# A two-layer graph network on one core: edges sorted by source in four runs instead of one

**Profiler page.** How to read it: one execution, slowest core, us unless ns; L and a number is a source line. 1 busy time by engine, 2 the same in 40 slices (tenths; PEclk the granted TensorE clock), 3 DMA queues, 4 the chain that set the end, 5 groups by cost and what they waited for, 6 DMA issues and landing times. The chain is left out here.

```text
span 5502.1 us, 122372 instructions
## 1 busy us (share of the span) xinstructions
PE 3873.8 (70%) x29142; PEld 3479.3 (63%) x29143; DVE 3460.9 (63%) x13278; ACT 2318.1 (42%) x5463; POOL 3456.9 (63%) x3537
## 2 busy tenths in 40 slices
PE   1105777877777777777699977777777777777772
PEld 1104666767776666667699766666666666666662
DVE  8996555555555555555688676565666666666657
ACT  3424555555555555555577532222222222222221
POOL 4604777777777777777100047777777777777771
PEclk9557888888889889888899878888888888888875
DMA  5002222222222222222688522222222222222242
GB/s 179 0 0 68 61 62 62 62 61 62 62 62 62 62 62 62 61 62 60 197 266 266 151 55 54 54 54 54 54 54 54 54 54 54 54 54 54 54 49 33
DMA packets 675814, 404.54 MB, mean 74 GB/s; under 512 B 541975, under 2 KB 561985, under 8 KB 675380
## 3 DMA queue, kind: packets, MB, share of 16 engines
q1 hardware_dynamic: 565668, 177.98, 15.2%
q0 software_dynamic: 110096, 225.97, 15.0%
HBM read 280.28 MB, written 139.81 MB: 76 GB/s over the span
## 5 line engine op out<-in xcount | busy, mean ns | idle before, releaser
L666 POOL DMA_INDIRECT messages<-msg,place x1708 | 1655.8, 969 | 756.5 <-issue 504.2
L979 POOL DMA_INDIRECT xg<-x_nodes,source x1708 | 1626.5, 952 | 530.2 <-issue 513.0
L1070 PE MATMUL ps_l<-xg,ewT 128*128 128x129 f32 x3416 | 597.2, 327 | 581.7 <-DMA xg<-x_nodes,source 554.9
L1070 PEld LDWEIGHTS ps_l<-xg,ewT 128*128 128x128 f32 x3416 | 500.6, 224 | 683.9 <-issue 683.7
L1112 ACT COPY ewT<-ps_ewT 128x512 f32<-128x512 f32 x427 | 249.9, 585 | 1540.4 <-PE ps_ewT L1060 1532.7
L611 PE MATMUL ps_filter<-weights,act 128*128 128x128 f32 x3416 | 549.2, 309 | 464.3 <-DVE act L560 461.0
L611 PEld LDWEIGHTS ps_filter<-weights,act 128*128 128x128 f32 x3416 | 457.4, 208 | 590.7 <-DVE act L560 588.9
L1051 PE MATMUL ps_w<-ident,meta_l 128*128 128x128 f32 x3416 | 758.2, 350 | 8.8 <-DVE other L1007 8.8
L1051 PEld LDWEIGHTS ps_w<-ident,meta_l 128*128 128x128 f32 x3416 | 668.9, 243 | 48.3 <-DVE other L1007 9.2
L553 DVE TENSOR_TENSOR place<-outside,meta 128x4 int32<-128x4 f32 x427 | 73.7, 173 | 903.9 <-DMA messages<-msg,place 903.4
L592 PE MATMUL ps_pre<-filtT,w 128*128 128x128 f32 x3416 | 589.6, 327 | 0.0
(11 more groups left out here) (262 smaller groups left out, 6695.2 us busy)
## 6 DMA issues: line engine op xcount, KB each, us to landing
msg_in<-messages SPq DMA_DIRECT2D x451, 258.0 KB, 3.2
messages<-msg,place POOLq DMA_INDIRECT x1708
xg<-x_nodes,source POOLq DMA_INDIRECT x1708
f_ones<-filters_by_dst SPq DMA_DIRECT2D x854, 20.0 KB
filters_by_dst<-in_edge_attr SPq DMA_DIRECT2D x1, 16160.0 KB, 61.8
meta<-meta_by_dst SPq DMA_DIRECT2D x854, 4.0 KB
meta_l<-meta_by_dst SPq DMA_DIRECT2D x854, 4.0 KB
x_nodes<-in_x SPq DMA_DIRECT2D x4, 832.0 KB, 11.6
```

Of the source, the lines that this page charges most:

```text
L666: pool.indirect_dma_start(t.messages, bass.IndirectOffsetOnAxis(ap=place[u][:, k:k + 1], axis=0), msg[u][:, k, :], None).then_inc(scattere ...
L979: pool.indirect_dma_start(xg[u][:, k, 0:D], None, t.x1_dram, bass.IndirectOffsetOnAxis(ap=source[u][:, k:k + 1], axis=0)).then_inc(gathere ...
L1070: last = nc.tensor.matmul(ps_sum[b][:, at:at + MSG], share[b][:, k, :], xg[u][:, k, :], start=(k % K == 0), stop=(k % K == K - 1))
```

**Starting point.**

| what | value |
|---|---|
| median of 3 runs | 5506.2 us (5500.84 to 5516.22) |
| the profiled execution, its span | 5503.7 us, 5502.1 us |
| busy: TensorE, VectorE, ScalarE, GpSimd | 3873.8, 3460.9, 2318.1, 3456.9 us |
| sums by src: first and last matmul | 2659.1, 3108.1 us |
| there, 2750 to 3050 us: TensorE busy, granted clock | 290.6 of 300 us, 1.0 |
| a load of msg_in: size, median from issue to landing | 258.0 KB, 3.2 us |
| gathers of the attention: first and last start | 3226.4, 5372.2 us |

**Reference program.**

```python
h = x @ W_in2f
Wij = (ssp(f_ij @ W_f1 + b_f1) @ W_f2 + b_f2) * rcut_ij[:, None]
x_ij = h[idx_j] * Wij                                  # idx_j = dst
agg = segment_sum(x_ij, idx_i, num_segments=6250)      # idx_i = src
x1 = layernorm(x + ssp(agg @ W_o1 + b_o1) @ W_o2 + b_o2)
alpha = exp(w - segment_max(w, dst)[dst]); alpha = alpha / segment_sum(alpha, dst)[dst]
agg = normalize(segment_sum(alpha[:, None] * x1[src], dst))
out = layernorm(x1 + layer(normalize(0.5 * (x1 @ W_self + b_self + agg @ W_nb + b_nb))))
```

**Modification.** The columns of edges are cut into four runs of 256, 512, 384 and 464 (128 edges to a column), consecutive in the order by dst. Each run is sorted by src block apart and has its own region of the message array. The tiles of src blocks are turned by TensorE, so that ranks come from a matmul with a triangle and not from scans; the prologue ranks the first run, the others are ranked in between the message steps. In these, some buffers become single and some operations cover two steps. The sums run as before behind all scatters, now in pairs of windows with three load buffers for pairs (before: eight for windows) and two PSUM buffers (before: four). GpSimd's share of the split of h falls from four operations to two; ScalarE takes the others. Attention is unchanged but for names.

```diff
+PHASE_COLS = (256, 512, 384, 464)
+GAP = G4
+UNITS = 12
+def phase_units(q):
+    most = (P * PHASE_COLS[q] - NBLK) // G4 + NBLK
+    return -(-most // UNITS) * UNITS
-NW4 = windows(G4, 1)
+UNIT0 = tuple(sum(phase_units(k) for k in range(q)) for q in range(PHASES + 1))
+NSUM = UNIT0[PHASES]
...
+def rank_in_tile(nc, t, out, b, mask, base16):
+    nc.tensor.matmul(out, t.before16[:, :], mask, start=True, stop=False, skip_group_check=True)
+    return nc.tensor.matmul(out, t.pick[:, bass.ds(b, 1)].to_broadcast([ROWS2, P]), base16, start=False, stop=True, skip_group_check=True)
...
 # prologue, vector
-            rank_buckets(nc, dve, t, hi_src[:, :], base["src"], pos[:, :], [fell[:, :].bitcast(U16), hi_next[:, :].bitcast(U16)],
-                         [next_i[:, :].bitcast(F32), hi_i[:, :].bitcast(F32)], rank_step)
+            for b in range(NBU):
+                dve.wait_ge(rank_made, b + 1)
+                wait(dve, rank_ok, b)
+                dve.sem_inc(t.ticks, 1)
+                v.copy_predicated(pos[:, :], masks[:, b, :].bitcast(U16), ps_r[b % 2][:, 0:C0]).then_inc(rank_ok, 1)
...
 # prologue, gpsimd: the split of h
-                g.tensor_copy(part(0), hq).then_inc(pool_h, 1)
-                g.tensor_tensor(rest[:, :, :], hq, part(0), ALU.subtract).then_inc(pool_h, 1)
-                g.tensor_copy(part(1), rest[:, :, :]).then_inc(pool_h, 1)
-                g.tensor_tensor(part(2), rest[:, :, :], part(1), ALU.subtract).then_inc(pool_h, 1)
+                g.tensor_tensor(hq, hq, t.h3[:, rows, 0, :], ALU.subtract).then_inc(rest_ok, 1)
+                g.tensor_tensor(t.h3[:, rows, 2, :], h[:, rows, :], t.h3[:, rows, 1, :], ALU.subtract).then_inc(part2_ok, 1)
...
 # messages: ranks and counts of runs 1 to 3, by rounds of eight steps
+RANK = {1: (0, 7, 8), 2: (7, 14, 8), 3: (14, 27, 4)}
+COUNT = {2: (0, 7), 3: (7, 14)}
+            def at7():
+                ranked(1)
+                places(2)
+                tables(0)
+                tables(1)
...
-        ps_pre, ps_filter, ps_hdst = ([ps(f"{x}{u}", [P, STEP, P]) for u in range(2)] for x in ("ps_pre", "ps_filter", "ps_hdst"))
+        ps_pre, ps_filter, ps_hdst = [ps(f"ps_pre{u}", [P, STEP, P]) for u in range(2)], ps("ps_filter", [P, STEP, P]), ps("ps_hdst", [P, STEP, P])
...
 # sum_messages
-        msg = [sb(f"msg_in{u}", [P, STEP, MSG]) for u in range(BODY)]
+        self.msg = [sb(f"msg_in{r}", [P, 2, STEP, MSG]) for r in range(3)]
-        ps_sum = [ctx.enter_context(nc.psum_tensor(f"ps_sum{u}", [P, 4 * P], F32)) for u in range(B)]
+        self.ps = [ctx.enter_context(nc.psum_tensor(f"ps_sum{r}_{where}", [P, 4 * P], F32)) for r in range(2)]
+def load_pair(nc, sp, t, z, k, x, unit0):
+    wait(sp, z.made, PAIRS * k + (x - 2))
+    rows = load_rows(nc, sp, t.regs_src, 0, UNITS * k + (2 * x + unit0), 2, REGION[PHASES] - G4)
+    for d in range(2):
+        sp.dma_start(z.msg[x % 3][:, d, :, :].rearrange("p k d -> p (k d)"),
+                     t.messages[bass.ds(rows[d], G4), :].rearrange("(p k) d -> p (k d)", p=P)).then_inc(z.loaded[x % 3], 16)
+def total_pair(nc, pe, z, k, x):
+    pe.wait_ge(z.member_ok, PAIRS * k + (x + 1))
+    pe.wait_ge(z.member_act_ok, 2 * PAIRS * k + (2 * x + 2))
+    wait(pe, z.added, 2 * PAIRS * k + (2 * x - 2))
+    for d in range(2):
+        for c in range(STEP):
+            last = nc.tensor.matmul(z.ps[x % 2][:, d * P:d * P + D], z.member[x % 2][:, d, c, :], z.msg[x % 3][:, d, c, 0:D], start=(c == 0), stop=(c == STEP - 1))
+    last.then_inc(z.made, 1)
...
 # sum_messages: order of the stages of pair x on VectorE
-            steps(dve, NW4, (4, add), (0, locate), (1, classify))
+                    pair_step(k, x, N, (2, add), (0, locate), (0, classify))
```

More of the change, by code:

```diff
@@ L16 @@
 NBU = NBLK + 1
+NBX = 58
 PAD_NODE = NBLK * P
@@ L20 @@
 STEP = 4
+PHASE_COLS = (256, 512, 384, 464)
+PHASES = len(PHASE_COLS)
+COL0 = tuple(sum(PHASE_COLS[:q]) for q in range(PHASES + 1))
+WIDE = max(PHASE_COLS)
+GAP = G4
+GROUPS = -(-COLS // P)
+LAST = COLS - (GROUPS - 1) * P
+GROUP0 = tuple(c // P for c in COL0[:PHASES]) + (GROUPS,)
+ROWS2 = 64 + NBU
+MID = 56
+REGION = tuple(P * COL0[q] + GAP * q for q in range(PHASES + 1))
+SPARE = REGION[PHASES]
+UNITS = 12
 def windows(rows, unit):
@@ L113, in window_tables @@
     chain.then(v.scalar_tensor_tensor(s2[:, :], g[:, :], float(rows), s[:, :], ALU.mult, ALU.add))
-    chain.then(v.tensor_scalar(s[:, :], s2[:, :], float(ET - rows), None, ALU.min))
+    chain.then(v.tensor_scalar(s[:, :], s2[:, :], float(last_row), float(first_row), ALU.min, ALU.add))
     chain.then(v.tensor_scalar(pad[:, :], wb[:, :], NBLK - 0.5, -FAR, ALU.is_gt, ALU.mult))
@@ L160, in prologue @@
[L160 to L166, removed]
@@ new lines, in prologue @@
+        ps_r = [ps_rank, ps_tot[0]]
+        hiT16 = ps_rank[:, :].bitcast(BF16)
+        loaded = {k: sem(f"loaded_{k}") for k in ("x", "dst", "win", "weights", "tables", "src0", "src", "rest")}
+        fall_in, fall_out, meta_stored, zero_stored = (sem(k) for k in ("fall_in", "fall_out", "meta_stored", "zero_stored"))
+        cleared, consts, pool_step, fell_ready, flag_made, flag_ok, ordered = (sem(k) for k in ("cleared", "consts", "pool_step", "fell_ready", "flag_made", "flag_ok", "ordered"))
@@ L178, in _ @@
[L178 to L196, removed]
@@ new lines, in _ @@
+            sp.dma_start(src_i[:, 0:GROUP0[1], :], full_groups(a["src"], 0, GROUP0[1])).then_inc(loaded["src0"], 16)
+            for b in range(0, XB, QUADS):
+                end = min(b + QUADS, XB)
+                sp.dma_start(x[:, b:end, :], a["x"][b * P:end * P, :].rearrange("(b p) d -> p b d", p=P)).then_inc(loaded["x"], 16)
+                if b == 0:
+                    sp.dma_start(t.weights[:, 0, :], a["W_in2f"]).then_inc(loaded["win"], 16)
+            sp.wait_ge(cleared, 3)
+            sp.dma_start(src_i[:, GROUP0[1]:FULL, :], full_groups(a["src"], GROUP0[1], FULL)).then_inc(loaded["src"], 16)
@@ new lines, in _, with split @@
+            pool.sem_inc(ordered, 1)
+            def split(q):
+                rows = slice(4 * q, min(4 * q + 4, XB))
+                pool.wait_ge(part1_ok, q + 1)
+                g.tensor_tensor(t.h3[:, rows, 2, :], h[:, rows, :], t.h3[:, rows, 1, :], ALU.subtract).then_inc(part2_ok, 1)
+            for q in range(QUADS):
+                pool.wait_ge(part0_ok, q + 1)
+                hq, rows = h[:, 4 * q:min(4 * q + 4, XB), :], slice(4 * q, min(4 * q + 4, XB))
+                g.tensor_tensor(hq, hq, t.h3[:, rows, 0, :], ALU.subtract).then_inc(rest_ok, 1)
+                if q >= 2:
+                    split(q - 2)
@@ L284, in _, with quad @@
-            for q in range(NBP // 4):
+            def quad(q):
                 act.wait_ge(xT_made, q + 1)
@@ new lines, in sign @@
+            def sign(b):
+                wait(act, counted1, b - 1)
+                s.activation(signs[b % 2][:, :], phase_cols(t.hi, 1), ACT.Sign, bias=t.thresholds[:, b:b + 1]).then_inc(sign_ok, 1)
+            act.wait_ge(consts, 2)
+            act.wait_ge(loaded["src0"], 16)
+            copy_filters(0)
+            act.wait_ge(loaded["src"], 32)
+            for q in range(1, PHASES):
+                copy_filters(q)
+            for q in range(3):
+                quad(q)
+            act.wait_ge(hiT_ok, 2)
@@ new lines, in _ @@
+            b = 0
+            for q in range(3, QUADS):
+                quad(q)
+                while b < (q - 2) * 5:
+                    sign(b)
+                    b += 1
+            second(QUADS - 1)
+            act.wait_ge(ordered, 1)
+            act.wait_ge(loaded["src0"], 16)
+            act.wait_ge(loaded["src"], 32)
+            act.wait_ge(loaded["rest"], 64)
+            act.wait_ge(rank_ok, NBU)
+            for k, came in enumerate((w_r, src_i, dst_r)):
+                s.copy(t.meta[:, 0:GROUP0[1], :, k], came[:, 0:GROUP0[1], :]).then_inc(meta_cols, 1)
@@ new lines, in _ @@
+            nc.tensor.matmul(ps_small[:, 1, 0:NBU], t.before[:, :], count_d[:, :], start=True, stop=True).then_inc(totals_d, 1)
+            turn_hi(0, 0, GROUP0[1])
+            pe.wait_ge(loaded["x"], 64)
+            pe.wait_ge(loaded["win"], 16)
+            next_quad(0)
+            next_quad(1)
+            for b in range(NBU):
+                count(b)
+                if b == NBU // 2:
+                    next_quad(2)
+            next_quad(3)
+            pe.wait_ge(incl_ok, 1)
+            start_products(nc, t, ps_small[0:ROWS2, 3, 0:1], ps_small[:, 3, 64:64 + NBU + 1], t.incl[0:NBU, C0 - 1:C0]).then_inc(start_made, 1)
@@ L361, in _ @@
-            with dve.Fori(0, SPLIT, 3) as b:
-                for k in range(3):
-                    v.tensor_scalar(fell[:, :], hi_src[:, :], t.bucket_ids[:, bass.ds(b + k, 1)], 0.0, ALU.is_lt, ALU.add,
-                                    accum_out=below["src"][:, bass.ds(b + k, 1)]).then_inc(below_step, 1)
-                    dve.wait_ge(below_step, b + (k + 1))
```

(243 more changed lines are left out.)

925 lines of the change are left out of this document (618 added, 307 removed).

**Predicted.** Scatters were taken to pace the message stage and three load buffers the sums by src. From 5506 us, less 300 (earlier first scatter), plus 330 (sums) and 25 (tables), came 5560; the forecast was 5555 us, 5420 to 5680.

**After the run.** Change in run time: +3.2%.

The changed kernel takes 5690.0 us (5675.2 to 5696.2, 4 runs) beside 5510.1 us on the same chip: a ratio of 1.032, 95% interval 1.030 to 1.035. It is slower, as forecast, but by 180 us and not by some 50, just outside the range.

The account below looks back on a forecast made before the run.

Parts of the forecast that it names:

- The scatters set the message stage: Message stage: 1708 scatters, 967 ns each with some 300 ns of issue between, fill 2175.5 us; decoupled steps win nothing.
- 25 us for tables and ranks in that stage: Message stage: 25 us added for the table chains of ranks and counts, where the scatters' backlog may run out.
- First scatter near 170 us: Prologue: first scatter near 170 us instead of 469.4, 300 us saved, with GpSimd's split of h probably the pacer.
- the middle of the sum: Prologue: GpSimd's split of h, two of its four operations left, 13 x (2.99 + 2.65) = 73 us.
- the start of 40: Prologue: loads and flag ahead of the split of h, some 40 us.
- the tail of 55: Prologue: end of the ranks, tables and the pipeline's fill after the split of h, some 55 us.
- 612 windows of 451: Sums by src: four runs with partial windows make 612 windows; at TensorE's 1.0 us each, 612 us instead of 449.
- Four matmuls of 279 ns: Sums by src: the matmuls taken to make up TensorE's 1.0 us a window.
- 2.55 us a pair by three buffers: Sums by src: a buffer's cycle of 7.6 us for three pairs; 306 pairs take 780 us, 330 more than before.
- The other side: Sums by src: loads land early, TensorE sets 2.0 us a pair, run ends near 5400 us; chance of faster 0.3.

**Why the prediction came out on the right side and too small.**

The prediction said slower, 5555 us in 5420 to 5680; 5690 us were measured. The main cause is the sums by src: they take 817 us and not 449, 368 more. With the old loop put back on the 612 new windows they take 625, so 176 us come with the windows that four separate runs add, and 192 us with the new loop, whose three load buffers set its pace: with six buffers and nothing else the stage takes 682. The scatters' stretch adds 85 us, since one long VectorE operation holds scatters up (100 us in all). The prologue gives back only 262 us.

- **The scatters set the message stage, their number stays, so decoupling gains nothing.** Right: issue gaps are 514.7 us beside 504.2, and with the long operation apart the stretch is 2165.5 us beside 2175.5.
- **25 us for tables and ranks in that stage.** This is the step that failed most, and twice over. The stretch grew by 85 us, and not for that reason: with the one-hot rows made by short operations and ranks and tables left in place, it is 10 us shorter than before. What was missed is a side effect of an edit that looked like a saving: one VectorE operation of 1024 columns (1.23 us) in place of eight of 0.25 us, 263 us of VectorE in all for 436. 148 scatters started under one and ended 0.83 us after its end, for 100 us in all; with eight short operations in its place, whose other operand is a scalar, one long scatter is left. The Trainium skill's page "SBUF — State Buffer", section "Who interferes with whom", says that a VectorE instruction with two SBUF inputs contends with a GpSimd instruction that reads SBUF. The scatters here agree, each of the 148 held to the end of the operation. The same section tells of a probe in which a tensor_tensor, the kind of this operation, did not stall DMA; here it held up scatters from GpSimd's queue by up to a microsecond, and the measurement decides.
- **First scatter near 170 us, the split of h on GpSimd as the pacer.** It came at 207.7. The split was priced at 13 x 5.64 us by means of rows in which GpSimd ran beside VectorE's long scans and copies (4.24 us for a subtraction that started under a scan, 1.15 to 1.37 under neither); now it takes 2.3 us a batch and waits for ScalarE. The rank copies, 22 us of work, are spread from 69 to 161 us, since their matmuls take turns in TensorE's program with batches of h and counts, at a granted clock of 0.59. So the middle of the sum, 73 us from the first split to the end of the ranks, measured 126 (35 to 161 us); the start of 40 measured 35 and the tail of 55 measured 47. That is the 38 us. The pacer was wrong: a duration was carried over without asking what ran beside it, and TensorE's work on ranks, h and counts, mostly at the lower level of its clock, was not in the sum. The kernel before had a granted clock of 0.50 from 150 to 450 us. What the clock alone costs here was not tried.
- **612 windows of 451, at 1.0 us each by TensorE's pace.** Right in the count, and 1.02 us a window with the old loop put back. "Four matmuls of 279 ns" is a misreading that did no harm: the rows hold eight overlapping records a window, 0.96 us of busy TensorE.
- **2.55 us a pair by three buffers.** Mechanism right: with six buffers and nothing else the stage fell to 682 us, 2.23 a pair. The size was a little short: 2.67 us were measured, a cycle of 8.0 us for 7.6. From the release of a buffer to locating took 4.5 us in the mean where 3.9 were set down: the row numbers' way into registers (0.47 us) and the second load's turn (0.52) had too little room in it. ScalarE's part was shorter than forecast. The Trainium skill's "DMA: Bandwidth & Descriptors", section "Latency and other measured facts", has a floor of some 600 ns for such a register load; this trace shows 0.47 us, and the measurement decides. The term is short by 38 us over 306 pairs, some 12 of them the one wait for the node features on the same queue.
- **The other side** (TensorE still sets the sums, near 5400 us) would have needed more than three buffers; even with six TensorE is busy 588 of 682 us.

The terms missed by 38 (first scatter), 60 (message stage) and 38 us (sums), all on the slow side, and the small borders cancel: that is the distance from 5555 to 5690. With the old loop of the sums and short one-hot operations put back together the kernel took 5418.7 us, 91 less than before the change, so the early start by runs is worth its windows (262 us for 176); pairs, buffers and the wide operation spent it.

**What to carry to other kernels.**

Count the cycle of a load buffer from the release to the next use (register loads, issue, landing, all that stands between landing and release), divide by the buffers, and compare with the engine's own time: halving the operations by pairing did not pay here, where the buffers fell from eight windows to six. Beside indirect DMAs on GpSimd's queue that set the pace, keep VectorE's operations with two tile operands short, or use a scalar operand; fewer and wider ones saved time here on an engine that had slack, and cost it on the one that had none. Splitting a sort into runs buys an early start, and pays for it with partial windows where the sorted order is walked later.

**What the runs showed of the hardware that was not expected.**

An indirect scatter from GpSimd's queue, 0.96 us at the median, lasted up to 2.01 us when it started under a VectorE operation of 1.23 us with two tile operands. With eight such operations of 0.28 us each in its place, six scatters over 1.15 us started inside one; in both forms a scatter that was held ended 0.83 us after the operation's end at the median. With a scalar operand a scatter that started under one took 0.96 us at the median and 1.03 at most, and VectorE waited instead: 153 of 1708 operations took over 0.35 us for 0.25, in the median until the scatter's end. GpSimd's own subtraction of 128x512 shows the same in the kernel before: 4.24 us when it started under a scan of VectorE, 2.70 under a predicated copy, 1.15 to 1.37 under neither, and 1.15 us in the kernel after, where no scan of 1616 columns runs beside it.

Between the sums and the first gather the same matmuls kept TensorE busy from 70.8 to 97.7 us over the seven profiled executions, at granted clocks from 0.75 down to 0.57; all the rest of that border took 33 to 34 us in each.
